# Four graph layers on one core: weights on GpSimd's queue, slab issues between ScalarE's row sums, later pairs for degrees and layer 0's epilogue

### Which function is being tuned?

```python
# layer 0 (DEGREE)
inv_deg = 1.0 / (jnp.sum(adj, axis=1) + beta)
agg = adj @ x + beta[:, None] * x
out = inv_deg[:, None] * agg @ kernel + bias
# layer 1 (CONCAT)
h_cat = jnp.concatenate([x, adj @ x], axis=-1)
out = jnp.maximum(jnp.einsum('nd,od->no', h_cat, W) + b, 0.0)
# layer 2 (BATCHNORM)
h = A @ (x @ W) + b      # then a batch norm over the nodes and a leaky ReLU
# layer 3 (SAGE)
deg = jnp.clip(jnp.sum(adj, axis=1, keepdims=True), 1.0)
out = h @ W_self + (adj @ h / deg) @ W_neigh
# each layer
x = _layernorm(x + out)
```

### What does the change do?

The ten loads of weights and biases leave SyncE's queue. GpSimd issues them: two behind its first slab's folds, the other eight behind chunks 2, 3 and 4, each group with its own semaphore. ScalarE issues its halves of slabs 2 and 3 one part at a time, after each of its row sums of slabs 0 and 1, where slab 2 was issued ahead of the sums and slab 3 between those of the two slabs. The first row sums of a chunk come right behind the copy of the aggregate in all chunks; before, they came ahead of it in chunk 1, and behind the degrees later. `degrees` is no longer part of `weights`: it runs at pair 4 of the next chunk (pair 6 behind chunk 0), and all of layer 0's weight products run at pair 1 (pair 6 behind chunk 0 before). The epilogue of layer 0 runs at pairs 12 to 15 (10, 11, 12 and 14 before; behind chunk 0 at 14 and 15 as before). The turning of w1 moves from chunk 1 to chunk 6.

```diff
@@
 WEIGHTS_AT, OWN_AT = 1, 12
 EPILOGUE_AT = (10, 11, 12, 14)
-FIRST_WEIGHTS_AT, FIRST_EPILOGUE_AT = 6, (14, 15, 15, 15)
+DEGREE_EPILOGUE_AT = (12, 13, 14, 15)
+FIRST_EPILOGUE_AT = (14, 15, 15, 15)
+FIRST_DEGREES_AT, DEGREES_AT = 6, 4
@@ loads
+        def load_part(engine, i, q, h):
+            k, t = divmod(i, SLABS)
+            a, s = divmod(k % CHUNKS, BLOCK_SET)
+            half = slice(HALF * h, HALF * (h + 1))
+            engine.dma_start(raw[lanes(q), i % RAW_RING, :, half], adj_slabs[a, s, slab_part(k, t), q][:, :, half],
+                             ).then_inc(slab_loaded[i % RAW_RING] if h else half_loaded[i], 16)
@@ SyncE
-            def load_constants():
-                sp.dma_start(w0[:, :], w_degree).then_inc(constants_loaded, 16)
-                sp.dma_start(bias0[:, 0, :], bias_degree.partition_broadcast(P)).then_inc(constants_loaded, 16)
...
             for i in range(SLAB_COUNT):
...
                 load_slab(sp, i, (0, 1))
-                if i == 1:
-                    load_constants()
@@ GpSimd
-                    pool.wait_ge(constants_loaded, CONSTANTS)
+                    pool.wait_ge(first_constants_loaded, FIRST_CONSTANTS)
...
+            def load_constants(c):
+                if c == 2:
+                    pool.dma_start(w1, w_concat).then_inc(constants_loaded, 16)
+                    pool.dma_start(bias1[:, 0, :], bias_concat.partition_broadcast(P)).then_inc(constants_loaded, 16)
+                    pool.dma_start(w2[:, :], w_batch).then_inc(constants_loaded, 16)
+                if c == 3:
+                    pool.dma_start(w3_self[:, :], w_self).then_inc(constants_loaded, 16)
+                    pool.dma_start(w3_neighbour[:, :], w_neighbour).then_inc(constants_loaded, 16)
+                if c == 4:
+                    for to, a in ((bias2, bias_batch), (gamma2, gamma), (beta2, shift_batch)):
+                        pool.dma_start(to[:, :], a.rearrange("(p a) -> p a", a=1)).then_inc(constants_loaded, 16)
+            fold_slab(0)
+            pool.dma_start(w0[:, :], w_degree).then_inc(first_constants_loaded, 16)
+            pool.dma_start(bias0[:, 0, :], bias_degree.partition_broadcast(P)).then_inc(first_constants_loaded, 16)
             for c in range(CHUNKS):
-                fold_slab(SLABS * c)
+                if c:
+                    fold_slab(SLABS * c)
                 fold_slab(SLABS * c + 1)
                 make_biased(c)
+                load_constants(c)
+            pool.wait_ge(constants_loaded, CONSTANTS)
@@ ScalarE
-            def sum_rows(c, t):
+            def sum_rows(c, t, loading=None):
                 for f in range(FOLDS):
                     act.wait_ge(rows_folded, FOLDS * (SLABS * c + t) + f + 1)
...
                     done.then_inc(rows_summed, 1)
+                    if loading is not None:
+                        if f == 0 and loading >= RAW_RING:
+                            free_slab(act, loading)
+                        load_part(act, loading, 2 + f % 2, f // 2)
...
             load(0)
             load(1)
-            load(2)
-            sum_rows(0, 0)
-            load(3)
-            sum_rows(0, 1)
+            sum_rows(0, 0, loading=2)
+            sum_rows(0, 1, loading=3)
             load(4)
             for c in range(1, CHUNKS):
-                if c == 1:
-                    sum_rows(c, 0)
                 copy_agg(DEGREE, c - 1)
+                sum_rows(c, 0)
                 load(SLABS * c + 3)
                 copy_degrees(c - 1)
-                if c > 1:
-                    sum_rows(c, 0)
-                if c == 2:
-                    place_w1()
                 root(DEGREE, c - 1, (c - 1) % 2)
                 normalize(DEGREE, c - 1)
                 load(SLABS * c + 4)
                 sum_rows(c, 1)
+                if c == CHUNKS - 1:
+                    place_w1()
@@ VectorE, chunk
-                    behind = FIRST_EPILOGUE_AT if layer == DEGREE and c == 1 else EPILOGUE_AT
+                    behind = EPILOGUE_AT
+                    if last_layer == DEGREE:
+                        behind = DEGREE_EPILOGUE_AT if last_c else FIRST_EPILOGUE_AT
@@ TensorE, weights and chunk
-                if layer == DEGREE:
-                    degrees(c)
...
-                    pe.wait_ge(constants_loaded, CONSTANTS)
+                    pe.wait_ge(first_constants_loaded, FIRST_CONSTANTS)
...
-                    if layer == DEGREE and c == 1 and n == 7:
+                    if layer == DEGREE and c == CHUNKS - 2 and n == 7:
                         turn_w1()
-                    if last_c is not None and n == (FIRST_WEIGHTS_AT if layer == DEGREE and c == 1 else WEIGHTS_AT):
+                    if last_c is not None and n == WEIGHTS_AT:
                         weights(last_layer, last_c)
+                    if last_layer == DEGREE and n == (DEGREES_AT if last_c else FIRST_DEGREES_AT):
+                        degrees(last_c)
```

More of the change, by code:

```diff
@@ L28 @@
 LOOPS = 16 * SLABS
-CONSTANTS = 16 * 10
+FIRST_CONSTANTS, CONSTANTS = 16 * 2, 16 * 8
 EPS = 1e-5
@@ L180, in gnn_layers @@
         x_loaded = [[sem(f"x_loaded_{a}_{h}") for h in range(2)] for a in range(SLABS)]
-        loops_loaded, constants_loaded = sem("loops_loaded"), sem("constants_loaded")
+        loops_loaded = sem("loops_loaded")
+        first_constants_loaded, constants_loaded = sem("first_constants_loaded"), sem("constants_loaded")
         stored = sem("stored")
@@ L225, in load_slab @@
             a, s = divmod(k % CHUNKS, BLOCK_SET)
-            part = slab_part(k, t)
             if i <= HALVED:
                 for h in range(2):
-                    half = slice(HALF * h, HALF * (h + 1))
-                    loaded = slab_loaded[i % RAW_RING] if h else half_loaded[i]
                     for q in quadrants:
-                        engine.dma_start(raw[lanes(q), i % RAW_RING, :, half], adj_slabs[a, s, part, q][:, :, half],
-                                         ).then_inc(loaded, 16)
+                        load_part(engine, i, q, h)
                     if k == 0:
-                        load_x(engine, part, h, quadrants)
+                        load_x(engine, slab_part(k, t), h, quadrants)
             else:
                 for q in quadrants:
-                    engine.dma_start(raw[lanes(q), i % RAW_RING, :, :], adj_slabs[a, s, part, q],
+                    engine.dma_start(raw[lanes(q), i % RAW_RING, :, :], adj_slabs[a, s, t, q],
                                      ).then_inc(slab_loaded[i % RAW_RING], 16)
```

### What does the profiler show before the change?

The page is one execution under the profiler, slowest core; times in us unless marked ns, Lnnn a source line. Parts: engine busy times, 40 slices in busy tenths (PEclk is TensorE's granted clock), DMA queues, the critical chain, the costliest instruction groups (busy, mean ns, idle before and its releaser), DMA issues.

```text
span 1005.6 us, 7910 instructions
## 1 busy us (share of the span) xinstructions
PE 951.9 (95%) x2566; PEld 448.6 (45%) x2566; DVE 755.8 (75%) x1124; ACT 218.1 (22%) x805; POOL 173.6 (17%) x95
## 2 busy tenths in 40 slices
PE   3869999999999999999999999999969999999995
PEld 1324444444445455454554444444433444444442
DVE  2568799899977766777767777777768977887771
ACT  0354455655511101110111000000024211101101
POOL 1556577657400000000000000000012000000000
PEclk9989999999999999999999999999989999999998
DMA  9999999999999898988988999999982799999800
GB/s 235 273 340 294 314 314 319 285 265 310 286 342 276 271 296 258 273 260 270 299 248 277 316 294 298 309 307 305 312 265 86 241 333 317 309 295 291 283 0 21
DMA packets 156232, 273.68 MB, mean 272 GB/s; under 512 B 5760, under 2 KB 35360, under 8 KB 156192
## 3 DMA queue, kind: packets, MB, share of 16 engines
q1 hardware_dynamic: 81088, 137.90, 46.1%
q10 hardware_dynamic: 75040, 135.28, 43.1%
q0 software_dynamic: 64, 0.02, 0.0%
HBM read 271.07 MB, written 2.10 MB: 272 GB/s over the span
## 4 chain that ended last, share of the span: by engine, by line
PE 83%; SPq 6%; DMA 4%; DVE 4%; ACT 1%; issue 1%; POOL 0%; POOLq 0%; ACTq 0%; DVEq 0%
PE agg L699 78%; DMA raw<-in_adj 4%; SPq L232 3%; PE y L766 2%; DVE turned L539 2%; SPq L243 1%; PE y_own L782 1%; PE y_own L733 1%; PE y L764 1%; ACT projected L347 1%; DVE stats L597 0%; ACT odd L389 0%; PE own_turned L722 0%; PE rows_turned L774 0%; DVE newton L611 0%
## 5 line engine op out<-in xcount | busy, mean ns | idle before, releaser
L539 DVE STREAM_TRANSPOSE turned<-raw 128x1024 f32<-128x1024 f32 x512 | 622.7, 1234 | 204.9 <-PE agg L699 167.8
L699 PE MATMUL agg<-turned,odd 128*128 128x512 f32 x1024 | 448.6, 594 | 2.2 <-ACT odd L389 2.2
L699 PEld LDWEIGHTS agg<-turned,odd 128*128 128x128 f32 x1024 | 191.2, 191 | 227.9 <-issue 219.4
L699 PE MATMUL agg<-turned,even 128*128 128x512 f32 x512 | 230.1, 609 | 17.2 <-DVE turned L539 8.5
L699 PE MATMUL agg<-turned,projected 128*128 128x512 f32 x512 | 220.6, 592 | 0.0
L312 POOL TENSOR_TENSOR projected<-raw 128x1024 f32<-128x1024 f32 x64 | 148.9, 2361 | 98.9 <-ACT projected L347 60.4
L699 PEld LDWEIGHTS agg<-turned,even 128*128 128x128 f32 x512 | 98.8, 195 | 141.6 <-issue 114.9
L699 PEld LDWEIGHTS agg<-turned,projected 128*128 128x128 f32 x512 | 97.0, 190 | 120.5 <-issue 120.3
L347 ACT ACTIVATE projected<-projected 128x256 f32<-128x256 f32 x256 | 102.4, 401 | 16.5 <-issue 14.6
L335 POOL TENSOR_TENSOR even<-even,normed_t 128x512 f32<-128x512 f32 x8 | 10.1, 1263 | 501.7 <-ACT normed_t L425 501.7
L383 ACT ACTIVATE std<-var_eps 128x4 f32<-128x4 f32 x32 | 6.6, 205 | 219.8 <-DVE var_eps L605 219.4
(11 more groups left out here) (86 smaller groups left out, 298.5 us busy)
## 6 DMA issues: line engine op xcount, KB each, us to landing
raw<-in_adj ACTq DMA_DIRECT2D x118, 1024.0 KB, 15.4
raw<-in_adj SPq DMA_DIRECT2D x118, 1024.0 KB, 13.8
raw<-in_adj SPq DMA_DIRECT2D x20, 512.0 KB, 15.5
raw<-in_adj ACTq DMA_DIRECT2D x20, 512.0 KB, 15.3
out<-even SPq DMA_DIRECT2D x32, 64.0 KB, 13.8
even<-in_x SPq DMA_DIRECT2D x8, 128.0 KB, 12.2
even<-in_x ACTq DMA_DIRECT2D x8, 128.0 KB, 13.7
normed_t<-in_L_gnn_W SPq DMA_DIRECT2D x1, 128.0 KB, 9.3
```

The source lines that it names most:

```text
L539: done = nc.vector.transpose(turned[:, p % TURNED_RING].rearrange("p b (g r) -> p g b r", g=GROUPS), squares)
L699: last = nc.tensor.matmul(agg[:, k % 2, :], operand, turned[:, p % TURNED_RING, b, :], start=n == 0 and b == 0, stop=n == PAIRS - 1 and b ...
```

### What were the times without the change?

| | |
|---|---|
| median of 3 runs | 1004.76 us (1004.64 to 1006.2) |
| the profiled execution, its own time | 1007.46 us |
| its span | 1005.6 us |
| TensorE (PE) busy | 951.9 us, 95% |
| VectorE (DVE) busy | 755.8 us, 75% |
| ScalarE (ACT), GpSimd (POOL) busy | 218.1 us, 173.6 us |
| DMA | 273.68 MB, mean 272 GB/s |
| mean granted TensorE clock | 0.985 of full speed |

### Faster or slower?

Run time stayed within half a per cent, down by 0.31%.

| | before | after |
|---|---|---|
| median of 12 runs | 1008.23 us | 1005.01 us |
| lowest and highest of them | 1004.64, 1009.61 us | 1004.45, 1006.24 us |
| the profiled execution, its own time and its span | 1007.46, 1005.6 us | 1006.24, 1004.4 us |
| granted TensorE clock over the span | 0.985 | 0.984 |

By the timed runs the change makes the kernel a little faster: the ratio is 0.9969, with a 95% interval of 0.9957 to 0.9981, some 3.1 us. The two traces differ by less, 1.2 us, and the lowest runs by 0.2 us; what went away are above all the runs of before that lay 3 to 5 us over its lowest. The three runs of before that the forecast started from, median 1004.76 us, are among its twelve and lie at their lower end; the trace of after has the longest span of its twelve runs (1002.6 to 1004.4 us).

The account below looks back on a forecast made before the run. Only the first 130 us, where TensorE waits, could give time back: about 2 us by pair 6, 3 to 4 from chunk 3 and the clock, perhaps 1 by slab 5, some 6 in sum; predicted 999 us, 991 to 1004.8.

Parts of the forecast that it names:

- Slab 2's wait: TensorE's 8.2 us wait ahead of chunk 1 for slab 2's first turned squares: nearly all of it should go.
- A new wait at the first weight product: At pair 1 of chunk 1 TensorE, arriving near 55 us, waits about 8 us for ScalarE's copy of the aggregate.
- the end of that issue: ScalarE's issue of slab 4, held back by a full queue, estimated to end at 63 us instead of 68.2.
- the end of pair 6: In chunk 1, pair 6 ends near 75 us; before, the product ended near 77: about 2 us gained.
- its way to a slower time: Slab 4's issue finishes no earlier, aggregate comes at 70 us, later epilogue adds waits: 1008 us; chance of slower 0.13.
- Chunk 3 and the clock: Degrees at pair 4 remove most of chunk 3's 1.8 us wait and clock fall; with chunk 1's clock, 3 to 4 us.
- slab 5's arrival: Small packets out of the crowded stretch are worth perhaps 1 us more by the time slab 5 arrives.
- The later epilogue: In the slower case it pushes each chunk's second row sums past the next aggregate copy, 2 us in several chunks.

### Why was the prediction right in its direction and wrong in its size?

**The main cause.** The kernel gained 3.1 us, half of the forecast 6, because the weight loads left SyncE's queue for GpSimd's, eight of the ten also later. With that move alone the kernel before went to a ratio of 0.9915 (0.9882 to 0.9948); with it undone, the rest of the change kept no gain clear of noise, at 1.0013 (0.9972 to 1.0055). On the one chip where both ran, the medians were 1004.44 and 1014.63 us, and 1010.51 for the kernel before. The queue does not seem to be all of it: with all ten loads at once on GpSimd's queue the gain was 1.2 us (0.2 to 2.2, another chip), so part of the 3.1 us seems to come from bringing eight of them later; how much is not settled.

What the other parts are worth is less sure. By single traces they cost about 2 us: with the weights moved alone the span was 1002.3 us, with the full change 1004.4; with the weights left on SyncE's queue the other parts took it from 1003.1 to 1005.6 us (four traces) to 1007.4 and 1007.8. By medians, on different chips, the full change is only 0.6 us above the weights moved alone (1005.01 and 1004.44 us).

**Slab 2's wait, forecast to go: right.** TensorE waited 8.2 us ahead of chunk 1. SyncE now issues slab 2 from 31.50 us, 8 us earlier, and the wait is gone. The rate from 40 to 50 us rose from 212 to 333 GB/s, which is 1.2 MB in 10 us. Much of this lead was lost again: from 65 to 70 us the rate was 196 GB/s, before 349, so that by 70 us the two kernels had moved 20.0 and 19.5 MB. Why the rate fell there no run shows.

**A new wait at the first weight product, forecast at 8 us and measured at 15.5: the step that failed.** The change moved chunk 0's weight product from pair 6 to pair 1 of chunk 1. The forecast saw that it would wait there for ScalarE, which copies the aggregate only behind its issue of slab 4, and put the end of that issue at 63 us, 5 us earlier than before; it gave no reason for that figure. ScalarE reached the issue earlier, at 55.07 against 60.02 us, but ended at 70.04, later than the 68.2 of before. In all eleven traces, of seven kernels, this issue ended between 66.9 and 70.9 us, though it started anywhere from 53.9 to 60.3: asking sooner did not end it sooner. With the weights in SyncE's queue it ended by 68.6 us, without them at 69.1 or later. The likely reason is that the end is set by how fast the data ahead in the queue drain: from 55 to 70 us the queues of SyncE and ScalarE moved 2.2 MB each, and the four parts that went into ScalarE's are about 2.1 MB. ScalarE's instruction stream stood for 14.97 us at four DMA instructions, and the copy of the aggregate that TensorE needed stood behind them. The Trainium skill, "DMA: Bandwidth & Descriptors", section "Issuing engines are not separate DMA queues", calls the sequencer's time to initiate a DMA "usually small relative to the DMA itself". In this stretch of the trace it is not small: up to 5.31 us for one part of 512 KB, where such parts landed a median 15.8 us after their issue.

So the end of pair 6, forecast at 75 us and 2 us ahead of before, came at 82.2 us with the degrees, 5 us behind. The stretch from the start of the product to there was forecast well, at 11 us; it took 11.5.

The forecast had named the copy at 70 us as its way to a slower time. It came at 70.08 us, and the kernel was still not slower. Two runs show what the wait was worth: with the first product put back from pair 1 to pair 6, five pairs run ahead of it, the wait is 7.1 us and the span 999.3 us, 5.1 below the full change; with the copy put ahead of slab 4's issue the wait is 0.4 us and the span 1000.6, because 8.4 us of waits appear behind ScalarE's next work instead. By the traces 4 to 5 us of the forecast 6 went into this one placement; by the medians (1002.27 and 1002.96 us, on another chip than the 1005.01) 2 to 3 us.

**Chunk 3 and the clock, forecast at 3 to 4 us, and slab 5's arrival, at 1 us: right in kind and too small, for a reason that was mostly missed.** Behind chunk 0's weight product and degrees TensorE goes on at 82.2 us, before at 77.3: some 5 us behind. It has caught up behind chunk 2's product, which stands in chunk 3 (130.9 us with 0.35 us of degrees still to come, against 131.4 with the degrees done), and leads by 1.8 us behind the next one (159.7 and 0.35 still to come, against 161.9). That is 6.7 us won back; of the lead, 1.2 us are left at the end. Before, TensorE waited 1.8 us in chunk 3 and ran at 0.93 of the clock from 125 to 150 us; after, there is no wait and the clock is 1.00. The forecast gave this to the later place of `degrees`. With the weights moved alone, `degrees` stood at pair 1 as before and did not wait either; with the weights put back and `degrees` at pair 4, the product waited 3.1 us there instead. So the earlier slab 5, for which VectorE's wait ended at 98.4 us with the weights moved alone against 105.8 before, was enough, and the later place of `degrees` without it did not spare chunk 3 a wait. The forecast had priced slab 5's arrival at 1 us.

**The later epilogue, feared as a cost of 2 us in several chunks: did not show.** From chunk 2 on no copy of an aggregate makes TensorE wait more than 0.6 us in the full change.

**What stays open, and luck.** The trace of after is 1.2 us shorter than the first of before, and three more of before span 1003.1 to 1004.5 us, no longer than the 1004.4 of after. The medians differ by 3.1 us. The rest lies in longer runs, which the two kernels with the weights in SyncE's queue show (the kernel before 1004.6 to 1009.6 us in the runs of the result, up to 1020.9 on another chip; the change with the weights put back 1007.5 to 1019.5) and the five with the weights on GpSimd's queue do not (each within 4.0 us). The forecast did not think of them: it started from three runs of before with a median of 1004.76 us, against which the 1005.01 of after would be no gain. So the direction came out right in part by luck. No trace of a longer run was caught. It would fit that, with slab 5 on the path as in the traces with the weights in SyncE's queue, every slower transfer delays the end, but this is only argued.

### What carries over to other kernels?

A DMA instruction that its queue does not take at once holds up what stands behind it in its engine's instruction stream (here 14.97 us); look for small results behind it that another engine waits for, and do not expect an earlier start of the issue to give an earlier end. When a wait upstream is removed, look at once for the next release on the same path: here 8.2 us saved at slab 2 stood again in full at the weight product, and moving the product to an earlier pair made the new wait longer. Try small loads on another queue than the one that feeds the first big transfers, and later if they can wait; and it is worth timing many runs, since what such a move takes away can be the spread more than the shortest time.

### What did the runs show of the hardware?

- With the same ten weight loads issued between 31 and 40 us, the core moved 207 to 212 GB/s from 40 to 50 us when they were in SyncE's queue, and 310 GB/s when they were in GpSimd's.
- ScalarE's issue of the same four parts ended between 66.9 and 70.9 us in eleven traces of seven kernels, though it started anywhere from 53.9 to 60.3 us.
- An issue by ScalarE of a 512 KB part took 0.32 us behind a pause and up to 5.31 us behind others; four in a row took 14.97 us.
- The runs of a kernel on one chip spread over up to 15 us with the weights in SyncE's queue, and over 0.8 to 4.0 us in the five kernels with them on GpSimd's.
- During its 15.5 us of rest TensorE's granted clock fell from 1.00 (55 to 60 us) to 0.50, the lower of its two levels, 1.2 GHz (65 to 72.6 us). The product behind the rest took 2.07 us at that level, and 1.05 us in chunk 2 at the full clock.
